# A graph network on one core: SyncE's column by halves, node numbers loaded ahead, sums copied by ScalarE

## The chip, the cores and the metric

One Trainium2 chip, one of its cores. The metric is the device time of one execution in microseconds (us). The engines are PE (TensorE), DVE (VectorE), ACT (ScalarE), Pool (GpSimd) and SP (SyncE), each with its own instruction stream; they meet through semaphores. SP computes nothing here and issues transfers, as ACT and Pool do beside their work.

## What is computed

Two layers of message passing over N = 12500 nodes and E = 200000 edges with D = 128 features, all float32. The edges are sorted by their target `dst`; `src` is random.

```python
# layer 0
msg = relu(concat([x[src], edge_attr]) @ W_msg + b_msg)
mean_msg = segment_sum(msg, dst) / max(counts, 1)
h = layer_norm(concat([x, mean_msg]) @ W_upd + b_upd) * gamma + beta
x = layernorm(x + relu(h + x))
# layer 1
hW = gelu(layer_norm(x)) @ W_conv
agg = segment_sum(hW[src] * dinv[src] * dinv[dst], dst)   # with self loops
f = layer_norm(x + agg + b_conv)
x = layernorm(x + x + gelu(gelu(f @ W1 + b1) @ W2 + b2))
```

## The kernel before

**Tiling.** The edges are cut into 391 groups of 512 (128 partitions by J = 4 edges), the nodes into 25 batches of 512 (the first has 212). Since each node has 16 edges on average, a batch's sums are complete about 16 groups after those of the batch before (`PACE` = 16). A preparation phase computes `table0` = x times the upper half of `W_msg` into DRAM, sorts the indices into tiles and clears `sums`. Then `together(0)` runs the edges and nodes of layer 0 side by side and writes `table1`, and `together(1)` does so for layer 1, with a barrier of all engines between them.

**A group.** Pool gathers 4 columns (j = 0 to 3) of 128 table rows, one indirect DMA each, into one of 8 slots of `got` (L585). It may do so when the slot's former group, k - 8, has been used and when ACT has laid the indices (`lay_indices`, L607, six steps ahead). In layer 0 the rows are added to the product of the edge features (`add`, L782), ACT applies relu (L729), and PE sums the messages by target with a one-hot matrix (L761) into a window of 64 nodes, which DVE adds to `sums` (`flush`, L789). In layer 1 the gathered rows go to PE directly.

**Columns that Pool leaves out.** In each round of 16 groups, group 15 is special. In layer 1 three of its columns are not gathered: ACT (two thirds) and DVE copy single columns of `table_t`, the transposed table that lies in SBUF (`fill`, L696), by node numbers that each loads into registers from `xs` (L690), and PE transposes them back. In both layers, from group 31 on, its column 0 is not gathered by Pool either: SP issues 128 DMAs of one row each into `single`, 8 at each of 16 steps (`fetch_single`, L640, after a load of 8 numbers from `xs_sp`, L634), waits at the end until all have landed (L643), tells ACT (L644), and ACT copies `single` into its slot (`put_single`, L652). The next round's first row waits for that copy. The numbers in `xs_sp` (24 x 128 words, 4 bytes each, from places in `src` that don't adjoin) come by one DMA at the start of layer 0 (L624). Those in `xs` come by three small DMAs a round, issued by SP in layer 1 after waits for ACT and DVE (`next_column`, L672, L659).

**A batch of nodes.** Its stages ("hops" -5 to 14) are spread over some 20 steps between the group stages of all engines, at fixed places written out by `run_together`: at step t an engine first runs its group stages, each at its own lag, then the hops that fall on t. Engines run their streams in order, so a wait holds whatever stands behind it. `copy_sums` (L950, L1138) moves the batch's sums on DVE when the last flush is in; SP loads x1 for layer 1 one step before that (L1132), and stores the results (L1052, L1073, L1239). The place of a hop's step in its round is `READY + 1 + hop * 12 // 14` with `READY` = 9.

## Time and profile before

| | us |
|---|---|
| median of 3 runs | 3924.97 (3924.61 to 3925.42) |
| the profiled execution | 3922.27 |
| its span, first to last instruction | 3919.7 |
| Pool busy in it | 2867.7 |
| PE busy | 2464.9 |
| DVE busy | 1822.5 |
| ACT busy | 1611.6 |

Busy time leaves out the issue of DMAs and the work of an engine's sequencer (registers, loads of a number, semaphores), so SP has none and Pool's idle is partly its own dispatch. "x3010" in a row is a count. In a row of the timeline the numbers are start and duration in us, and the bracket holds the idle time of the engine before it and what ended it. In a row of waits they are the total, the number of waits and the longest. The first gather of layer 0 starts at 73.11 us, the first of layer 1 at 2032.86 us.

### The profile page before, as it was taken

Reading aid. Unit: us, or ns where it says so; the run is one execution under the profiler, and the core shown is the slowest. Engines: PE = TensorE matmul, PEld = TensorE weight load, DVE = VectorE, ACT = ScalarE, POOL = GpSimd, SP = SyncE. Lnnn points to the kernel's source line nnn. Section 1 sums busy time; section 2 is a strip of 40 time slices with the busy share of each in tenths; the row PEclk is TensorE's granted clock in tenths of the full one; section 3 lists DMA queues with packets and bytes.
Section 4 is the critical chain, followed back from the end, with each engine's and each line's share of the span. In section 5 each row is a group of like instructions: output and inputs, shape, how many; then the busy total and the mean of one; then the engine's idle time right before and its main releaser. Section 6 shows DMA issues by size and latency. Waiting matters only on the chain. (4 is left out here: it accounts for less than half of the span.)

```text
span 3919.7 us, 98345 instructions
## 1 busy us (share of the span) xinstructions
PE 2464.9 (63%) x15223; PEld 2202.5 (56%) x15223; DVE 1822.5 (46%) x8268; ACT 1611.6 (41%) x8430; POOL 2867.7 (73%) x3023
## 2 busy tenths in 40 slices
PE   5777777767776777676744565555555555554555
PEld 5766666666766666666634454444444444443454
DVE  4445544554455445544543444444444434444443
ACT  2333333333333333333334455445545544554452
POOL 4777777777777777777747777777777777777774
PEclk8878778878777777788865556556555655655566
DMA  7444444444444444444422222222222222222221
GB/s 185 116 114 119 119 121 114 118 119 121 114 116 119 121 116 116 119 122 116 116 65 57 63 61 61 66 61 61 63 63 61 60 64 62 60 62 63 59 60 47
DMA packets 206298, 356.72 MB, mean 91 GB/s; under 512 B 76699, under 2 KB 84646, under 8 KB 205589
## 3 DMA queue, kind: packets, MB, share of 16 engines
q0 software_dynamic: 96320, 197.46, 19.9%
q10 hardware_dynamic: 58798, 104.82, 9.2%
q1 hardware_dynamic: 50470, 48.43, 4.1%
q14 instruction: 684, 5.60, 0.5%
q8 instruction: 26, 0.43, 0.0%
HBM read 324.84 MB, written 25.60 MB: 89 GB/s over the span
## 5 line engine op out<-in xcount | busy, mean ns | idle before, releaser
L585 POOL DMA_INDIRECT both_got<-table,both_idx x3010 | 2843.1, 945 | 996.1 <-issue 880.2
L761 PE MATMUL both_window<-both_hot,both_got 128*128 128x64 f32 x3128 | 667.2, 388 | 744.8 <-DVE sums L789 320.1
L761 PEld LDWEIGHTS both_window<-both_hot,both_got 128*128 128x128 f32 x3128 | 623.9, 297 | 811.1 <-DVE both_hot L772 473.8
L696 ACT COPY both_cols_t<-table_t 128x1 f32 x6144 | 653.3, 187 | 367.2 <-issue 363.1
L729 ACT ACTIVATE both_msg<-both_msg 128x512 f32<-128x512 f32 x391 | 246.2, 630 | 916.1 <-DVE both_msg L782 905.9
L761 PE MATMUL both_window<-both_hot,both_msg 128*128 128x64 f32 x3128 | 463.3, 298 | 247.6 <-issue 179.0
L782 DVE TENSOR_TENSOR both_msg<-both_ps_p,both_got 128x512 f32<-128x512 f32 x391 | 269.8, 690 | 725.4 <-DMA both_got<-table,both_idx 517.5
L761 PEld LDWEIGHTS both_window<-both_hot,both_msg 128*128 128x128 f32 x3128 | 443.3, 219 | 277.7 <-issue 203.1
L742 PE MATMUL both_ps_p<-wm,both_eaT 128*128 128x128 f32 x3128 | 505.7, 315 | 0.0
L696 DVE COPY both_cols_t<-table_t 128x1 f32 x3072 | 368.7, 154 | 235.4 <-issue 232.8
L742 PEld LDWEIGHTS both_ps_p<-wm,both_eaT 128*128 128x128 f32 x3128 | 473.8, 231 | 0.0
L789 DVE TENSOR_TENSOR sums<-both_window,sums 128x64 f32 x782 | 175.6, 225 | 613.0 <-PE both_window L761 386.8
L735 PE MATMUL both_ps_e<-ident,both_ea 128*128 128x128 f32 x1564 | 302.4, 325 | 140.3 <-ACT both_eaT L725 129.7
L772 DVE TENSOR_TENSOR both_hot<-rel,both_fixed 128x256 f32<-128x256 f32 x782 | 322.1, 412 | 136.8 <-issue 119.8
L725 ACT COPY both_eaT<-both_ps_e 128x512 f32<-128x512 f32 x391 | 227.5, 582 | 192.6 <-PE both_ps_e L735 190.5
L735 PEld LDWEIGHTS both_ps_e<-ident,both_ea 128*128 128x128 f32 x1564 | 206.0, 164 | 164.8 <-ACT both_eaT L725 118.7
L607 ACT COPY both_idx<-srci 128x4 int32 (+1 forms) x782 | 148.3, 190 | 163.0 <-DMA both_got<-table,both_idx 82.5
L846 ACT ACTIVATE both_n_sd<-both_n_mv,one_eps 128x4 f32<-128x4 f32 (+1 forms) x125 | 36.3, 291 | 435.0 <-DVE both_n_mv L837 420.3
L1141 DVE TENSOR_TENSOR both_z<-both_x,both_fixed 128x512 f32<-128x512 f32 (+1 forms) x25 | 17.2, 686 | 249.0 <-DMA both_x<-x_dram 249.0
L874 ACT ACT_TABLE_LOAD x100 | 128.3, 1283 | 1.7
L1214 PE MATMUL both_ps_z<-both_w,both_fT 128*128 128x128 f32 (+1 forms) x800 | 115.5, 287 | 5.9 <-ACT both_fT L1203 5.9
L959 PE MATMUL both_ps_t<-ones_row,both_cr 1*128 1x1 f32 (+1 forms) x200 | 49.4, 364 | 105.2 <-ACT both_cr L915 104.3
(135 smaller groups left out, 2174.3 us busy)
## 6 DMA issues: line engine op xcount, KB each, us to landing
both_ea<-in_edge_attr ACTq DMA_DIRECT2D x390, 256.0 KB
both_single<-table SPq DMA_DIRECT2D x5888, 0.5 KB
both_got<-table,both_idx POOLq DMA_INDIRECT x3010
xb<-in_x SPq DMA_DIRECT2D x24, 256.0 KB, 6.6
table<-tb SPq DMA_DIRECT2D x24, 256.0 KB, 3.6
both_xb<-in_x SPq DMA_DIRECT2D x24, 256.0 KB
x_dram<-both_x SPq DMA_DIRECT2D x24, 256.0 KB
table<-both_u SPq DMA_DIRECT2D x24, 256.0 KB
```

The lines of the kernel that those rows point to most:

```text
L585: pool.indirect_dma_start(out=got[:, s, j, :], out_offset=None, in_=table, in_offset=bass.IndirectOffsetOnAxis(ap=idx[:, s, j:j + 1], axis ...
L607: act.copy(idx[:, s, :], srci[:, bass.ds(se.item(i, k), 1), :].rearrange("p a j -> p (a j)")).then_inc(idx_ok, 1)
L696: copied = act.copy(to, row_of) if eng is act else dve.tensor_copy(to, row_of)
L725: act.copy(eaT[:, k % 2], ps_e[:]).then_inc(ea_c, 1)
L729: act.activation(msg[:, k % 4], msg[:, k % 4], ACT.Relu).then_inc(relu_ok, 1)
L735: last = pe.transpose(ps_e[:, j, :], ea[:, k % 4, j, :], ident[:])
L742: last = pe.matmul(ps_p[k % 2][:, j, :], eaT[:, k % 2, j, :], wm[:, 1, :], start=True, stop=True)
L761: last = pe.matmul(win_sum[k % 2], rows, hot[:, k % 4, j, :], start=(j == 0), stop=(j == J - 1))
L772: dve.tensor_tensor(hot[:, k % 4], spread(at, [P, J, WINDOW]), spread(win_at.unsqueeze(1), [P, J, WINDOW]), ALU.is_equal).then_inc(hot_ok, 1)
L782: dve.tensor_tensor(msg[:, k % 4], ps_p[k % 2][:], got[:, s], ALU.add).then_inc(add_ok, 1)
L789: dve.tensor_tensor(to, win_sum[k % 2], to, ALU.add).then_inc(flushed, 1)
L874: act.activation(table_of[:, at:at + 1], one_eps[0:1, 0:1], function)
```

## The change

SP's column moves from group 15 to group 7 of each round (`SHIFT` = 8) and is put in place in two halves of 64 rows: each half has its own semaphores, ACT waits for them itself and copies the half (`put_half`), and SP, which no longer waits for its rows or signals, waits before a half's first row only for ACT's copy of that half a round earlier. Numbers live in one tile `xs` of four partitions: the first row is loaded in layer 0 at the step where it is first needed, with a wait right behind it, and the three others (the columns of ACT and DVE) by three DMAs of 24 x 128 words each at SP's step 376 of layer 0, after its last single; `first_columns` and `next_column` are gone, and `fill` reads its numbers at an address that moves with the round. ACT copies the sums of all batches but the last (`copier`), waiting for `flushed` in both layers; the bias in layer 1 is added by DVE in a step of its own. `flush` loads its base without a bounds assertion.

```diff
-        xs_sp = sb("xs_sp", [1, OWN_GROUPS, P], I32)
+        xs = sb("xs", [1 + COLS, OWN_GROUPS, P], I32)
...
             got_used = add_ok if layer == 0 else seg_ok
 
             if own is not None:
-                xs = sb(L + "xs", [1, COLS, P], I32, ph)
                 cols_t = sb(L + "cols_t", [P, BUFS, P], F32, ph)
-                xs_in = [sem(f"xs_in{c}") for c in range(COLS)]
                 filled_act, filled_dve, col_t = sem("filled_act"), sem("filled_dve"), sem("col_t")
                 turn_fill_act, turn_fill_dve = sem("turn_fill_act"), sem("turn_fill_dve")
...
                 single = sb(L + "single", [P, D], F32, ph)
-                single_in, single_ok, single_put = [sem(f"single_in{r}") for r in range(4)], sem("single_ok"), sem("single_put")
+                half_in = [[sem(f"half_in{h}{r}") for r in range(2)] for h in range(2)]
+                half_put = [sem(f"half_put{h}") for h in range(2)]
                 numbers_in = sem("numbers_in")
 
             def has_single(k):
 
-                return by_sp and k % PACE == PACE - 1 and 1 <= k // PACE < OWN_GROUPS
+                return by_sp and k % PACE == PACE - 1 - SHIFT and k // PACE >= 1
+
+            def single_count(i, k):
+
+                return own_group(i, k)
...
 
+            def numbers(eng, rows, column, group):
+
+                at = src[0:OWN_GROUPS * PACE * GROUP].rearrange(
+                    "(a m g p j) -> g j a m p", a=1, g=PACE, p=P, j=J)[group, column]
+                with nc.allow_non_contiguous_dma("the indices of columns that Pool leaves out"):
+                    eng.dma_start(xs[rows:rows + 1], at).then_inc(numbers_in, 16)
+
             def load_numbers(i, k):
 
-                if layer == 0 and not is_loop(i) and k == 4:
-                    numbers = src[0:OWN_GROUPS * PACE * GROUP].rearrange(
-                        "(a m g p j) -> g j a m p", a=1, g=PACE, p=P, j=J)[PACE - 1]
-                    with nc.allow_non_contiguous_dma("the indices of single columns"):
-                        sp.dma_start(xs_sp[:], numbers[0]).then_inc(numbers_in, 16)
+                if layer == 0 and not is_loop(i) and k == (OWN_GROUPS - 1) * PACE + SHIFT:
+                    for c in range(COLS):
+                        numbers(sp, 1 + c, J - COLS + c, PACE - 1)
 
             def fetch_single(i, k):
 
-                if not is_loop(i) and not 1 <= k // PACE < OWN_GROUPS:
+                m, first = own_group(i, k + SHIFT), SP_ROWS * ((k + SHIFT) % PACE)
+                if not is_loop(i) and not 1 <= m < OWN_GROUPS:
                     return
-                m, first = own_group(i, k), SP_ROWS * (k % PACE)
-                if layer == 0 and not is_loop(i) and k == PACE:
+                if layer == 0 and not is_loop(i) and k + SHIFT == PACE:
+                    numbers(sp, 0, 0, PACE - 1 - SHIFT)
                     sp.wait_ge(numbers_in, 16)
-                at = xs_sp[0:1, bass.ds(m, 1), first:first + SP_ROWS].rearrange("a m r -> a (m r)")
+                at = xs[0:1, bass.ds(m, 1), first:first + SP_ROWS].rearrange("a m r -> a (m r)")
                 nodes = nc.values_load_multi_w_load_instructions(
                     at, engines=[sp.engine], min_val=0, max_val=N - 1,
                     skip_runtime_bounds_check_because="the indices are those of nodes")[1]
-                if first == 0 and (is_loop(i) or k >= 2 * PACE):
-                    sp.wait_ge(single_put, m - 1)
+                h = first // HALF
+                if first % HALF == 0 and (is_loop(i) or m >= 2):
+                    sp.wait_ge(half_put[h], m - 1)
                 for r, node in enumerate(nodes):
-                    sp.dma_start(single[first + r:first + r + 1, :], table[bass.ds(node, 1), :]).then_inc(single_in[r % 4], 16)
-                if k % PACE == PACE - 1:
-                    for r in range(4):
-                        sp.wait_ge(single_in[r], m * (16 * P // 4))
-                    sp.sem_inc(single_ok, 1)
-
-            def put_single(i, k):
+                    sp.dma_start(single[first + r:first + r + 1, :], table[bass.ds(node, 1), :]
+                                 ).then_inc(half_in[h][r % 2], 16)
+
+            def put_half(h, i, k):
 
                 if not has_single(k):
                     return
-                act.wait_ge(single_ok, own_group(i, k))
+                m, rows = single_count(i, k), slice(h * HALF, (h + 1) * HALF)
+                for r in range(2):
+                    act.wait_ge(half_in[h][r], m * (16 * HALF // 2))
                 after(act, turn_act, got_used, se.done(i, k - SLOTS))
-                act.copy(got[:, k % SLOTS, 0, :], single[:]).then_inc(single_put, 1)
-
-            def load_column(m, c):
-
-                first = (m * PACE + PACE - 1) * GROUP
-                at = src[bass.ds(first, GROUP)].rearrange("(a p j) -> j a p", a=1, j=J)[J - COLS + c]
-                with nc.allow_non_contiguous_dma("the indices of one column"):
-                    sp.dma_start(xs[:, c, :], at).then_inc(xs_in[c], 16)
-
-            def first_columns():
-                for c in range(COLS):
-                    load_column(0, c)
-
-            def next_column(i, k):
-
-                c = complete(k)
-                if c is None or not is_loop(i) and k // PACE >= OWN_GROUPS - 1:
-                    return
-                m = own_group(i, k)
-                sp.wait_ge(filled_act, m * COLS + (c + 1))
-                sp.wait_ge(filled_dve, m * COLS + (c + 1))
-                load_column(m + 1, c)
+                act.copy(got[rows, k % SLOTS, 0, :], single[rows, :]).then_inc(half_put[h], 1)
 
             def fill(eng, i, k):
...
                     c, mine = n // CHUNKS, [o for o in range(COLS * CHUNKS) if filler(o) is eng and o // CHUNKS == n // CHUNKS]
                     if n == mine[0]:
-                        after(eng, turn, xs_in[c], (m + 1) * 16)
                         if is_loop(i) or k // PACE * COLS + c >= BUFS:
                             after(eng, turn, col_t, m * COLS + (c + 1 - BUFS))
                     first = n % CHUNKS * CHUNK
+                    at = xs[1 + c:2 + c, bass.ds(m, 1), first:first + CHUNK].rearrange("a m r -> a (m r)")
                     nodes = nc.values_load_multi_w_load_instructions(
-                        xs[0:1, c, first:first + CHUNK], engines=[eng.engine], min_val=0, max_val=N - 1,
+                        at, engines=[eng.engine], min_val=0, max_val=N - 1,
                         skip_runtime_bounds_check_because="the indices are those of nodes")[1]
                     for r, node in enumerate(nodes):
...
                 dve.tensor_tensor(msg[:, k % 4], ps_p[k % 2][:], got[:, s], ALU.add).then_inc(add_ok, 1)
 
             def flush(i, k):
-                first = dve.value_load(base_i[0:1, bass.ds(se.item(i, k), 1)], min_val=0, max_val=N)
+                first, = nc.values_load_multi_w_load_instructions(
+                    base_i[0:1, bass.ds(se.item(i, k), 1)], engines=[dve.engine], min_val=0, max_val=N,
+                    skip_runtime_bounds_check_because="the bases are those of nodes or N")[1]
                 dve.wait_ge(seg_ok, se.done(i, k))
                 se.reuse(dve, flushed, i, k, 1)
...
                 stages = {"sp": [], "pool": [(0, gather)], "act": [(-AHEAD, lay_indices)],
                           "pe": [(0, segment)], "dve": [(-1, one_hot), (1, flush)]}
                 if own is not None:
-                    stages["sp"] = [(-2, next_column)]
                     stages["act"] = stages["act"] + [(-1, put_columns), (-3, lambda i, k: fill(act, i, k))]
                     stages["pe"] = stages["pe"] + [(-2, turn_column)]
                     stages["dve"] = stages["dve"] + [(-3, lambda i, k: fill(dve, i, k))]
             if by_sp:
-                stages["sp"] = stages["sp"] + [(0, load_numbers), (-EARLY, fetch_single)]
-                stages["act"] = [(-2, put_single)] + stages["act"]
-            return stages, gathers_end, flushed, counted, seg_ok, first_columns
+                stages["sp"] = stages["sp"] + [(-EARLY, fetch_single), (0, load_numbers)]
+                stages["act"] = [(-3, lambda i, k: put_half(0, i, k)),
+                                 (-1, lambda i, k: put_half(1, i, k))] + stages["act"]
+            return stages, gathers_end, flushed, counted, seg_ok, numbers_in if by_sp else None
 
 
...
 
-            def copy_sums(i, k):
-                part = part_of(i, k)
-                summed(dve, turn_dve, i, k)
-                st.reuse(dve, e["conv"], i, k, 1)
-                dve.tensor_copy(aS[:, :, 0:part], nodes_of(sums, st.item(i, k), part)).then_inc(e["aS"], 1)
+            def copy_sums(eng, i, k):
+                if eng is not copier(i, k):
+                    return
+                part = part_of(i, k)
+                summed(eng, turn_dve if eng is dve else turn_act, i, k, flushed)
+                st.reuse(eng, e["conv"], i, k, 1)
+                to, sums_of = aS[:, :, 0:part], nodes_of(sums, st.item(i, k), part)
+                (dve.tensor_copy(to, sums_of) if eng is dve else act.copy(to, sums_of)).then_inc(e["aS"], 1)
+
+            def add_bias(i, k):
+                part = part_of(i, k)
                 dve.wait_ge(e["x_in"], st.done(i, k, 16))
                 st.reuse(dve, e["nrm"], i, k, 1)
                 dve.tensor_tensor(z[0:part], x1[0:part], spread(bias_at[0:part].unsqueeze(1), [part, J, D]),
...
                     "pe": [(1, conv), (5, transpose_n), (7, up), (9, down)],
-                    "dve": [(0, copy_sums), (2, residual), (4, norm2), (11, twice), (13, norm3)]}, \
+                    "dve": [(0, lambda i, k: copy_sums(dve, i, k)), (0, add_bias), (2, residual), (4, norm2), (11, twice), (13, norm3)]}, \
                 ended, weights, weights_ready
...
             dve.tensor_copy(base_i[:], least[0:1, :]).then_inc(done, 1)
 
-        def node_part(layer, ph, sem, st, summed, vector_at, keep=False, own=None):
+        def copier(i, k):
+
+            return dve if not is_loop(i) and k == BATCHES - 1 else act
+
+        def node_part(layer, ph, sem, st, summed, vector_at, flushed, keep=False, own=None):
...
-                stages, gathers_end, flushed, counted, seg_ok, first_columns = edge_stages(
+                stages, gathers_end, flushed, counted, seg_ok, numbers_in = edge_stages(
                     layer, ph, sem, se, win_at, own, True)
 
-                def summed(eng, turn, i, k):
+                def summed(eng, turn, i, k, which=counted):
 
                     groups = GROUPS if not is_loop(i) and k == BATCHES - 1 else (i + k) * PACE + READY
-                    after(eng, turn, flushed if eng is dve else counted, groups)
-
...
+
+                nodes, ended, weights, weights_ready = node_part(layer, ph, sem, st, summed, vector_at, flushed,
                                                                      layer == 0, own)
                 with nc.Block() as block:
                     @block.sync
                     def _(_):
-                        if own is not None:
-                            first_columns()
                         weights()
                         run_together(sp, stages["sp"], nodes["sp"])
                         ended()
+                        if layer == 0:
+                            sp.wait_ge(numbers_in, 16 * (1 + COLS))
 
                     @block.gpsimd
```

## Rows read from the trace of the kernel before

**Rows 1.** The page, part 5: GpSimd's gathers.
```profile
L585 POOL DMA_INDIRECT both_got<-table,both_idx x3010 | 2843.1, 945 | 996.1 <-issue 880.2
```

**Rows 2.** Windows, L585 alone: layer 0. Window, GpSimd busy (count), TensorE clock, DMA.
```profile
73.00:1997.20 1924.20, 1454.46 (x1541) 0.79 0.43 117
```

**Rows 3.** Timeline: first and last gathers of both layers, and layer 0's last add.
```profile
73.11 1.12 POOL L585 DMA_INDIRECT both_got<-table,both_idx  x1 [32.75 <-ACT both_idx L607]
...
1996.19 0.94 POOL L585 DMA_INDIRECT both_got<-table,both_idx  x1 [0.30 <-issue]
...
1998.72 0.69 DVE L782 TENSOR_TENSOR both_msg<-both_ps_p,both_got 128x512 f32<-128x512 f32 x1 [3.83 <-DMA both_got<-table,both_idx]
...
2032.86 0.94 POOL L585 DMA_INDIRECT both_got<-table,both_idx  x1 [35.73 <-ACT both_idx L607]
...
3878.65 0.94 POOL L585 DMA_INDIRECT both_got<-table,both_idx  x1 [0.30 <-issue]
```

**Rows 4.** GpSimd's waits from 3300 to 3880 us, and the timeline around 3325 us.
```profile
POOL both_got L585 <- ACT both_idx L607: 17.2, 22, 2.2
...
3312.19 0.69 DVE L1141 TENSOR_TENSOR both_z<-both_x,both_fixed 128x512 f32<-128x512 f32 x1 [16.16 <-DMA both_x<-x_dram]
...
3324.16 0.30 ACT L652 COPY both_got<-both_single 128x128 f32<-128x128 f32 x1 [4.32 <-SPq L644]
...
3325.36 0.94 POOL L585 DMA_INDIRECT both_got<-table,both_idx  x1 [1.72 <-ACT both_idx L607]
```

**Rows 5.** SyncE's waits, 300 to 1800 us (layer 0): total, times, longest.
```profile
SPq L640 <- ACT both_got L652: 65.9, 18, 4.3
```

**Rows 6.** SyncE's waits, 2400 to 3300 us (layer 1).
```profile
SPq L643 <- DMA both_single<-table: 13.4, 12, 1.5
```

**Rows 7.** SyncE's timeline over one round of 16 groups in layer 1.
```profile
2710.92 0.57 SPq L659 DMA_DIRECT2D both_xs<-in_src  x1
2712.67 27.39 SPq L640 DMA_DIRECT2D both_single<-table  x48
...
2787.72 0.57 SPq L659 DMA_DIRECT2D both_xs<-in_src  x1
```

**Rows 8.** Lines L690, L634, L1088: durations min/median/max in ns, first and last start.
```profile
L690 ACTq TENSOR_LOAD <-both_xs x768: 537/547/997, 2034.1 to 3834.1; - x192
...
L634 SPq TENSOR_LOAD <-xs_sp x187: 684/698/1257, 2404.2 to 3295.4; - x187
...
L1088 ACT COPY sums<-both_ps_t x25: 583/1107/1128, 183.5 to 2029.7; 128x512 f32 x21, 128x512 f32<-128x512 f32 x3, 128x212 f32<-128x212 f32 x1
```

**Rows 9.** ACT's waits over the same round, 2712.7 to 2789.5 us.
```profile
ACT both_n_sd L846 <- DVE both_n_mv L837: 13.3, 1, 13.3
```

**Rows 10.** Start of layer 0: timeline, with SyncE's wait in the list of waits.
```profile
72.53 1.01 SPq L624 DMA_DIRECT2D xs_sp<-in_src  x1
...
91.52 0.69 DVE L782 TENSOR_TENSOR both_msg<-both_ps_p,both_got 128x512 f32<-128x512 f32 x1 [18.22 <-DMA both_got<-table,both_idx]
...
102.78 0.69 DVE L782 TENSOR_TENSOR both_msg<-both_ps_p,both_got 128x512 f32<-128x512 f32 x1 [2.06 <-PE both_ps_p L742]
...
108.32 0.69 DVE L782 TENSOR_TENSOR both_msg<-both_ps_p,both_got 128x512 f32<-128x512 f32 x1 [0.77 <-issue]
...
SPq L634 <- DMA xs_sp<-in_src: 9.7, 1, 9.7
```

**Rows 11.** Windows, all engines: busy time (count), TensorE clock, DMA share, GB/s.
```profile
77.00:84.00 7.00, 4.44 (x24) 3.85 (x23) 0.00 (x0) 0.59 (x1) 5.45 (x6) 0.74 1.94 29
```

**Rows 12.** DMA queues, 73 to 84 us: packets, MB, share of 16 engines.
```profile
q1 hardware_dynamic: 3050, 0.01, 84.4%
```

**Rows 13.** Timeline near the end of layer 0: u of batch 22.
```profile
1902.79 0.69 DVE L1068 TENSOR_TENSOR both_u<-both_h,dinv 128x512 f32<-128x512 f32 x1
```

**Rows 14.** Timeline: adds of the first and the fourth of four groups.
```profile
1936.38 0.69 DVE L782 TENSOR_TENSOR both_msg<-both_ps_p,both_got 128x512 f32<-128x512 f32 x1 [4.21 <-DMA both_got<-table,both_idx]
...
1950.43 0.67 DVE L782 TENSOR_TENSOR both_msg<-both_ps_p,both_got 128x512 f32<-128x512 f32 x1
```

39 lines of the change are left out of this document (23 added, 16 removed).

## The prediction

> **What bounds the kernel now.** I read the page's busy shares first, then GpSimd's own rows, then what stands outside them. GpSimd (Pool) is the busiest engine, with 2843.1 us in the 3010 indirect gathers of L585, 73% of the span; the 880.2 us of "issue" idle between them are its own dispatch [rows 1]. A gather costs a pitch of 1.249 us: the 1541 of layer 0 [rows 2] start from 73.11 to 1996.19, that is 1923.08 us for 1540 pitches [rows 3]. Layer 1 has the other 1469; 1468 pitches make 1833.5 us, and its first and last start are 3878.65 - 2032.86 = 1845.8 us apart [rows 3]. The rest of the span is 73.1 us of preparation, 35.7 us of Pool's idle between the layers, and 41 us after the last gather. Only 12.3 us inside the two layers are neither gathers nor these.
>
> Where are they? Pool's waits after 3300 us give 17.2 us to "ACT both_idx" in 22 holes of up to 2.2 us [rows 4]. Every gather shows 0.3 us of idle, so 22 x 0.3 = 6.6 of that is plain dispatch and 10.6 us are real: seven long holes, one for each 16 groups, like the one at 3325.36, 1.72 us with 1.42 beyond the usual [rows 4]. The chain behind it is in the same rows: x1 lands late and DVE stands 16.16 us; ACT, late for that reason, waits 4.32 us more for SyncE's single column, lays the next indices late, and Pool runs dry. Behind all of it is SyncE. In layer 0 it waits for ACT once in 16 groups (65.9 us over 18) [rows 5]; in layer 1 it waits for nothing but its own last rows to land (13.4 us, 12 times) [rows 6]. Its round there takes 2787.72 - 2710.92 = 76.8 us from one issue of L659 to the same issue one round on [rows 7], where Pool needs 60 x 1.249 = 74.9. SyncE falls behind 1.9 us a round until the slack is used up, and then sets the pace: that is why the holes begin only after 3300 us.
>
> **The change, part by part.** *Pool's gathers*: 23 singles a layer and 72 columns before and after, so 3010 x 1.249 us stay. Nothing here shortens the bound itself; what can be won are the holes.
>
> *SyncE in layer 1*: the three issues of L659 go. From the start of one to the next row's issue it is 1.75 us (2710.92 to 2712.67) [rows 7], of which 0.70 is the load of numbers that stays [rows 8] and some 0.2 its register work: 3 x 0.85 = 2.5 us. The wait for landing goes too: 13.4 / 12 = 1.1 us [rows 6]. 76.8 - 2.5 - 1.1 = 73.2 us, under Pool's 74.9 even if the terms are half too large. The halves also give SyncE two steps more before ACT needs a buffer back. I take all seven holes: **-10.5 us**; bounds 0 (another wait fills them) and -12.3 (all that is not gathers).
>
> *ACT in layer 1*: per 16 groups it takes over the copy of the sums (1.11 us, by ACT's own 128x512 copy with a strided side) and a second put (0.30, as the one in [rows 4]), and its 32 loads of numbers get a moving address: 0.70 us where it is 0.55 now, by SyncE's loads of that kind [rows 8], with 0.1 for a register operation. 1.1 + 0.3 + 32 x 0.25 = 9.4 us at most. In one round ACT stands 13.3 us for DVE alone [rows 9], and that is the very lateness that goes. On the path it costs 0; without this cover it would be up to 9 us a round. DVE gives up its copy and pays 0.25 for 16 loads, some 3.4 us net, beside 10 us and more of standing for x1: 0. ACT's new wait for `flushed` has the next indices queued behind it, by some 4 us out of the six steps (30 us) that they are laid ahead: 0.
>
> *`flush`* loads its base without the assertion behind it, on DVE's sequencer, which has time between the groups; PE and DVE wait for two semaphores of a single where they waited for one: 0.
>
> *Layer 0's start*: SyncE asks for the same 3072 numbers at the same moment, and x of batch 0 now stands behind that wait; Pool's slots cover eight groups: 0. The last batch's sums stay on DVE, so both layers end in the chains of now (35.7 and 41 us): 0.
>
> *The numbers of the three columns* are the large term: three DMAs of 3072 words of 4 bytes, issued near the end of layer 0. The kernel before has one such DMA, at 72.53 us. SyncE's wait for it ends late, and DVE's first add comes at 91.52 after 18.22 us for its gathers [rows 10]. Meanwhile the DMA engines are full and move 29 GB/s from 77 to 84 us [rows 11], where 117 is usual [rows 2]; 3050 of its packets lie within 73 to 84 us [rows 12]. Gathers issued meanwhile are held until it ends, 0.9 us before the add: 90.6. Issue to landing was 18.1 us, less 2.5 for a plain landing (last gather 1996.19 to its add 1998.72 [rows 3]) is 15.6 us each; three in a row are 2.5 + 46.8 = 49.3 us. The lower bound is the packets' own 11 us each: 35.5.
>
> When? They follow the store of u of batch 22, whose source is ready at 1903.5 [rows 13]. So they start near 1904.1, when Pool begins group 372 (75 gathers before the layer's last). Pool may go on through group 379, since the slot of group k waits for the add of group k - 8: 31 gathers, to 1942.5. Add 372 comes at 1904.1 + 49.3 + 0.9 = 1954.3 and the indices 1.5 us later: Pool stands 1955.8 - 1942.5 = **+13.3 us**. By the lower bound it stands 0.
>
> Then 18 more adds have to be caught up while Pool finishes, which leaves 57.7 us for them. After the hold at the start three steps took 11.3 us and two more 5.5 [rows 10]; a batch's node work stretches three steps to 14.05 us [rows 14], 5.7 more than three of 2.77. Three slow steps, 15 at 2.77 and one batch: 58.5, excess 0.8. All 18 at the mean of the five, 3.36: 66, excess 8.5. I take **+2.5**, nearer the first, since the slow steps come once.
>
> The Trainium skill ("DMA: Bandwidth & Descriptors", section "Queues, rings and completion order") says that each DMA engine takes turns between its queues, packet by packet; by that the gathers would slip in between the words, and the numbers would cost Pool nothing (case (a) below). The same section says that a completion is written only after every earlier write of its engine, in whatever queue; with that the trace agrees, in gathers that land when the words have.
>
> **Sum**, against the profiled execution's 3922.27 us: -10.5 + 13.3 + 2.5 = 3927.6. The median of the runs is 2.7 above the profiled time, so 3930.3, rounded to 3930.5.
>
> **Rivals.**
> (a) *The numbers are hidden.* For it: the hold at the start ran beside four edge loads of 256 KB, and its packets were through in 11 us; up to some 37 us of hold Pool feels nothing. The time is 3925.0 - 10.5 = 3914.5. Against it: full engines at 29 GB/s.
> (b) *Slower: the catching up sets the end of layer 0.* Same hold, but a step takes more. From 3.2 us a step on, the excess passes 5.1 us and the time 3932.8; at the 3.75 of the first three steps [rows 10] it is 73 us for the 18, excess 15.5, and 3943. For it: the mean of five is 3.36. Against it: TensorE is rested after the hold.
> (c) *The seven holes stay*, since ACT takes SyncE's place with its moved loads. It decides from 13 us more a round, 0.35 us a load. Without a hold 3925, with it 3941. Against it: the 13.3 us of ACT's standing.
> (d) *SyncE's pace doesn't change*, its put waits being as long as what goes: as (c).
>
> **How the numbers follow.** The held case as summed, ending within 3920 and 3933: 0.42; (b) 0.32; (a) 0.20; (c) and (d) together 0.06. A measurement of this kernel tells 0.2%, 7.9 us, from no change. Faster, under 3917.1: (a) and 0.03 of the held case, 0.23. Same: the rest of the held case and half of (c) and (d), 0.42. Slower, over 3932.8: (b) and the other half, 0.35. The range goes from just under (a), 3913, to (b)'s 3943; the likeliest case's own is 3920 to 3933.
>
> **What would show it.** Layer 1: no hole of Pool over 1.3 us beyond its dispatch, DVE no longer standing 10 us and more for x1, and a wait of SyncE in each round. Layer 0: from 1906 to 1954 a dip to some 40 GB/s, no add of DVE in it, and one stand of Pool from 1942.5. If that stand is missing, (a) holds; if it is 13 us and Pool's idle between the layers has also grown from 35.7 us, (b) does. Another pitch than 1.249 us, or another number of gathers, would make all of this wrong.

## The result, and the profile of the changed kernel

| | before | after |
|---|---|---|
| median, us | 3924.78 (3923.76 to 3925.42, 8 runs) | 3913.32 (3908.26 to 3918.47, 8 runs) |
| ratio to before | | 0.9971, 95% interval [0.996, 0.9982] |
| the profiled execution | 3922.27 | 3918.47 |
| its span | 3919.7 | 3916.5 |

The kernel became 11.5 us faster by the medians, 0.3%; 3930.5 had been forecast, which is slower than before, with 3913 to 3943 as the range. The runs of the changed kernel lie 10 us apart where those before lie within 1.7.

The page of the changed kernel, part 5, the gathers (before: [rows 1]):

```profile
L590 POOL DMA_INDIRECT both_got<-table,both_idx x3010 | 2840.5, 944 | 996.7 <-issue 898.6
```

The same 3010 gathers take the same time. So the difference lies in what is not a gather, and the gathers' start times divide it (us, profiled executions; before by [rows 3]):

| | before | after | difference |
|---|---|---|---|
| first gather | 73.1 | 72.9 | -0.2 |
| first to last gather of layer 0 | 1923.1 | 1922.7 | -0.4 |
| last of layer 0 to first of layer 1 | 36.7 | 47.9 | +11.2 |
| first to last gather of layer 1 | 1845.8 | 1833.1 | -12.7 |
| last gather to the end of the span | 41.0 | 39.9 | -1.1 |
| span | 3919.7 | 3916.5 | -3.2 |

**Layer 1.** Pool's waits from 3300 to 3880 us, whole, and then SyncE's from 2400 to 3300 us (columns: total, times, longest):

```profile
POOL both_got L590 <- issue: 139.4, 457, 0.3
POOL both_got L590 <- PE both_window L752: 1.5, 5, 0.3
POOL both_got L590 <- ACT both_idx L612: 0.3, 1, 0.3
```

```profile
SPq L652 <- ACT both_got L663: 37.9, 12, 3.6
SPq L1242 <- DVE both_o L874: 1.0, 3, 0.4
```

No wait of Pool is longer than 0.3 us, its plain dispatch: the seven holes of [rows 4] are gone. SyncE now waits once a round for ScalarE, 37.9 / 12 = 3.2 us, where it waited for nothing but its own rows [rows 6]. Its work is thus 74.9 - 3.2 = 71.7 us a round. DVE's wait for x1, 16.16 us before the hole in [rows 4], does not occur at all from 3300 to 3880 us.

**The end of layer 0.** SyncE's timeline, then windows with all engines (busy time and count of PE, PEld, DVE, ACT and Pool, TensorE's granted clock, DMA share, GB/s), then DVE's timeline, additions alone, where the first row is group 371's:

```profile
1901.94 0.38 SPq L1070 DMA_DIRECT2D table<-both_u  x1
1902.37 25.18 SPq L628 DMA_DIRECT2D xs<-in_src  x3
```

```profile
1912.00:1930.00 18.00, 6.59 (x33) 5.66 (x31) 1.27 (x4) 3.47 (x6) 13.73 (x15) 0.50 1.09 57
1930.00:1950.00 20.00, 11.35 (x56) 10.26 (x54) 3.99 (x12) 3.69 (x9) 15.12 (x17) 0.50 1.05 84
1950.00:1965.00 15.00, 12.39 (x61) 11.85 (x62) 3.32 (x9) 4.34 (x8) 11.34 (x13) 0.50 0.53 149
```

```profile
1908.41 0.69 DVE L774 TENSOR_TENSOR both_msg<-both_ps_p,both_got 128x512 f32<-128x512 f32 x1 [6.17 <-DMA both_got<-table,both_idx]
1923.34 0.69 DVE L774 TENSOR_TENSOR both_msg<-both_ps_p,both_got 128x512 f32<-128x512 f32 x1 [13.66 <-DMA both_got<-table,both_idx]
1932.17 0.69 DVE L774 TENSOR_TENSOR both_msg<-both_ps_p,both_got 128x512 f32<-128x512 f32 x1 [7.57 <-DMA both_got<-table,both_idx]
1934.71 0.69 DVE L774 TENSOR_TENSOR both_msg<-both_ps_p,both_got 128x512 f32<-128x512 f32 x1 [1.27 <-DMA both_got<-table,both_idx]
1944.78 0.69 DVE L774 TENSOR_TENSOR both_msg<-both_ps_p,both_got 128x512 f32<-128x512 f32 x1 [8.10 <-PE both_ps_p L732]
...
2011.65 0.69 DVE L774 TENSOR_TENSOR both_msg<-both_ps_p,both_got 128x512 f32<-128x512 f32 x1 [1.10 <-PE both_ps_p L732]
```

```profile
1995.60 0.95 POOL L590 DMA_INDIRECT both_got<-table,both_idx  x1 [0.30 <-issue]
2043.48 0.94 POOL L590 DMA_INDIRECT both_got<-table,both_idx  x1 [46.94 <-ACT both_idx L612]
```

The DMA engines are full until 1950, as forecast. But groups go on arriving: four additions came in the 36.4 us after the first row, one in 9.1 us, where the forecast had none until 1954. Three of the four had waited for their gathers; the last waited for TensorE, and TensorE 5.85 us for edge features, whose loads come late as well. Pool never stood in layer 0 (last fence: its last gather is where it was before, 1996.19 in [rows 3]), though it came near: group 386 began at 1971.9, 2.9 us after the addition that emptied its slot, where in the kernel before this distance is never under 21 us. What came instead is lateness: the last addition is at 2011.65, 16 us after the last gather, where it was 2.5 [rows 3]. That makes Pool's idle between the layers 46.94 us in place of 35.73.

### The profile page after: what moved, and what is told of

The parts are those of the page before. It is cut to its first block and busy times, and to the rows that moved or that the text cites. A ratio compares the mean times of both kernels' runs of the same rounds, so it can differ in the third digit from the quotient of the medians.

```text
span 3916.5 us, 97481 instructions
## 1 busy us (share of the span) xinstructions
PE 2493.2 (64%) x15223; PEld 2228.3 (57%) x15223; DVE 1773.2 (45%) x8220; ACT 1675.2 (43%) x8525; POOL 2865.1 (73%) x3023
## 5 line engine op out<-in xcount | busy, mean ns | idle before, releaser
L752 PE MATMUL both_window<-both_hot,both_got 128*128 128x64 f32 x3128 | 686.5, 394 | 822.7 <-DVE both_hot L763 334.5
L752 PEld LDWEIGHTS both_window<-both_hot,both_got 128*128 128x128 f32 x3128 | 637.1, 302 | 892.6 <-issue 427.5
L752 PE MATMUL both_window<-both_hot,both_msg 128*128 128x64 f32 x3128 | 479.3, 305 | 314.3 <-DVE both_hot L763 157.7
L752 PEld LDWEIGHTS both_window<-both_hot,both_msg 128*128 128x128 f32 x3128 | 454.6, 224 | 351.1 <-DVE both_hot L763 179.3
L757 PE MATMUL both_window<-both_hot,ones_bf 128*1 128x64 bf16 x1564 | 115.2, 198 | 0.0
```

The lines of the kernel that those rows point to most:

```text
L752: last = pe.matmul(win_sum[k % 2], rows, hot[:, k % 4, j, :], start=(j == 0), stop=(j == J - 1))
```

## The experiments

Times are medians with the lowest and highest; ratios are to runs of the kernel before on the same chip. The kernels of each table under 1 and 4 ran on one chip, as `sums_dve` did with those of 4, and `sums_tt` with those of 3 and `heavy_sp`.

**1. When the numbers are asked for.** `spread`: the three number DMAs at separate steps of layer 0. The other two place only one or two of them where the change has three.

```
-                if layer == 0 and not is_loop(i) and k == (OWN_GROUPS - 1) * PACE + SHIFT:
+                if layer == 0 and not is_loop(i):
                     for c in range(COLS):
-                        numbers(sp, 1 + c, J - COLS + c, PACE - 1)
+                        if k == (14, 22, 30)[c]:    # late1: (14, 22, 376); late2: (14, 376, 376)
+                            numbers(sp, 1 + c, J - COLS + c, PACE - 1)
```

> The changed kernel with the three column-number DMAs moved from SyncE's step 376 of layer 0 to its steps 14, 22 and 30, one at a time. Theory A (the three DMAs hold back the other transfers for 50 us near the end of layer 0, and the groups that have to be caught up stretch the layer's end): the idle of GpSimd between the layers goes from 46.9 us back to about 35.7, layer 1 stays at 1833.1 us between its first and last gather, the run-to-run spread of 10 us shrinks to under 2, and the median is about 3907 us. Theory B (the layer's end grew because ACT now copies the sums and two halves): the idle between the layers stays near 47 and the median near 3913.

> One of the three DMAs stays at step 376, the other two at steps 14 and 22. Theory A: a hold of about 17 us delays adds by up to 14 us, and the 18 groups left take it back: idle between the layers 35.7 to 37, median 3907 to 3908. If any late DMA costs the same, whatever its length, 3913.

> Two of the three DMAs stay at step 376. Theory A: a hold of about 33 us, nearly all taken back by the end: idle between the layers 36 to 41, median 3907 to 3910. Linear in the number of DMAs would be 3911.

| | median, us | ratio | last gather of layer 0 to first of layer 1 |
|---|---|---|---|
| `spread` | 3909.36 (3909.07 to 3910.3) | 0.9957 [0.9943, 0.997] | 36.5 |
| `late1` | 3908.72 (3907.72 to 3909.0) | 0.9955 [0.9939, 0.997] | 36.8 |
| `late2` | 3908.66 (3908.45 to 3910.63) | 0.9956 [0.9941, 0.9971] | 37.9 |

With one or two DMAs the lateness costs 0.3 and 1.4 us; only the third makes it a matter of up to 11. Asked for apart, they cost nothing. The scatter of the runs falls from 10 us to 1.2, but that alone shows little: the kernel before, which has none of the three, scatters by 7.7 us on this chip. The cost of the preloading was one of time and place, not of the bytes.

**2. All four number DMAs at the start.** `early4`: the three stand ahead of the first row's, and SyncE waits for all four.

```
                 if layer == 0 and not is_loop(i) and k + SHIFT == PACE:
+                    for c in range(COLS):
+                        numbers(sp, 1 + c, J - COLS + c, PACE - 1)
                     numbers(sp, 0, 0, PACE - 1 - SHIFT)
-                    sp.wait_ge(numbers_in, 16)
+                    sp.wait_ge(numbers_in, 16 * (1 + COLS))
```

> All four DMAs of numbers in a row at the very start of layer 0, none later. If the hold is complete, as the prediction took it (65 us in which no gather lands), GpSimd stands about 27 us from 113 us on, and the time is near 3934. If it leaks (in the changed kernel six groups of gathers landed during the 50 us), GpSimd stands 5 to 12 us and the time is 3912 to 3919. The idle between the layers is 35.7 us in both cases.

One run: 3925.77 us. Pool's timeline, DVE's additions beside it, and what TensorE and SyncE did meanwhile:

```profile
140.25 0.94 POOL L590 DMA_INDIRECT both_got<-table,both_idx  x1 [0.30 <-issue]
158.34 0.94 POOL L590 DMA_INDIRECT both_got<-table,both_idx  x1 [17.16 <-ACT both_idx L612]
```

```profile
90.24 0.69 DVE L774 TENSOR_TENSOR both_msg<-both_ps_p,both_got 128x512 f32<-128x512 f32 x1 [18.65 <-DMA both_got<-table,both_idx]
...
123.92 0.69 DVE L774 TENSOR_TENSOR both_msg<-both_ps_p,both_got 128x512 f32<-128x512 f32 x1 [2.04 <-issue]
155.87 0.69 DVE L774 TENSOR_TENSOR both_msg<-both_ps_p,both_got 128x512 f32<-128x512 f32 x1 [29.56 <-issue]
```

```profile
70.81 51.84 SPq L628 DMA_DIRECT2D xs<-in_src  x4
...
146.10 0.24 SPq L902 DMA_DIRECT2D both_xb<-in_x  x1
...
152.35 0.67 PE L916 MATMUL both_ps_t<-ident,both_xb 53*128 53x53 f32 x4 [26.85 <-DMA both_xb<-in_x]
```

Here Pool did stand, by 16.9 us beyond its pitch, between the two numbers expected; but neither theory has its cause. The additions go on while the four DMAs are under way, six from 90.24 to 123.92. Then TensorE stands 26.85 us for x of the first batch, and with it all that comes behind in its order, so that 32 us pass without an addition. SyncE could ask for this x only at 146.10, behind its own wait for the numbers; in the changed kernel, where it waits for one DMA, it does so at 92.29. Gathers were moved all the while: Pool's queue carried 0.95 MB from 126 to 143 us, as much as 14 gathers ask for (128 rows of 512 bytes each). So this run does not measure how long full DMA engines hold back gathers: its stand is the price of what was queued behind SyncE's wait.

It does settle another point. The forecast took the 18 us before the first addition [rows 10] for the time until the words had landed. Here four times the words are in the queue, and the first addition comes at 90.24 all the same (91.52 in the kernel before).

**3. The suspected cost doubled, and the kernel again.** `six`: `for c in range(2 * COLS)`, the last three into rows of their own, and a wait for all. `after_again`: the changed kernel.

> The changed kernel with the suspected cost doubled: six DMAs of 3072 words in a row where it has three (the last three fetch the same numbers into other rows, unused), and layer 1 waits for all six. Theory C (the words leave room for about one group of gathers in 8 us, so Pool does not stand, but the groups of the last part of layer 0 are added late and have to be caught up at some 4.5 us each): the hold is 100 us, from 1904 to 2004, in which 12 groups are added and Pool runs eight groups ahead, just to where it would have to stand. Eight groups and the batch then take 36 us after the last gather, so the idle between the layers is 60 to 75 us and the time 3925 to 3940. Rival (the hold is no leak but a stop that only looks open, and Pool stands once its slots are full): Pool stands some 50 us, 3955 to 3975. Rival (the lateness between the layers has another cause, and is a matter of the run): 3908 to 3919.

> The changed kernel unchanged, for its profile alone: its runs lie between 3908 and 3918.5 us, and the profiled one was at the upper end. Theory C (what differs from run to run is how many groups are left to catch up when the numbers have landed, and how long each takes): the difference of this profiled run from the first, whatever it is, is found in the idle of Pool between the layers (47 us in the first run), with the same stretches of both layers within 1.5 us. Rival: it is found in the pitch of the gathers, or in layer 1.

`six` took 3925.24 us (3921.49 to 3931.76), ratio 1.0 [0.999, 1.001]; `after_again` 3910.92 (3907.28 to 3911.08). Both came out as expected: in `six` Pool stood once, by 2 us, and then for 59.7 between the layers (first fence); in `after_again` both layers' stretches are within 0.1 us of the first run's (1922.8 and 1833.1), and 10.0 of the 11.2 us between the two spans are the idle between them, 36.94 in place of 46.94 (second fence). The rest is a first gather 0.8 us earlier and an end 0.4 us shorter.

```profile
1987.45 0.94 POOL L590 DMA_INDIRECT both_got<-table,both_idx  x1 [2.25 <-ACT both_idx L612]
2056.85 0.94 POOL L590 DMA_INDIRECT both_got<-table,both_idx  x1 [59.73 <-ACT both_idx L612]
```

```profile
2032.77 0.94 POOL L590 DMA_INDIRECT both_got<-table,both_idx  x1 [36.94 <-ACT both_idx L612]
```

Why the same kernel differs by 10 us shows in `after_again`'s additions, of which the fifth (group 375) and the last stand here, and in its window:

```profile
1939.76 0.69 DVE L774 TENSOR_TENSOR both_msg<-both_ps_p,both_got 128x512 f32<-128x512 f32 x1 [5.90 <-PE both_ps_p L732]
...
2000.56 0.69 DVE L774 TENSOR_TENSOR both_msg<-both_ps_p,both_got 128x512 f32<-128x512 f32 x1 [1.10 <-PE both_ps_p L732]
```

```profile
1950.00:1965.00 15.00, 13.19 (x98) 12.52 (x96) 6.94 (x27) 4.82 (x9) 11.34 (x13) 0.89 0.35 102
```

Group 375 was added 5.0 us earlier (0.8 of it because the whole layer began earlier), and the other 15 steps took 60.8 us, 4.05 each, where the first run had 66.9, 4.46 each. In both runs TensorE's granted clock is about 0.50 (1.2 GHz) in the hold; from 1950 to 1965 it is 0.50 in the first run and 0.89 in this one, with 61 and 98 matmuls. So 4 us come from the hold and 6 from the steps behind it, in a stretch where the clock differed and TensorE was busy 12.4 and 13.2 of the 15 us. That the clock is the cause of the 6 was not tested apart.

**4. The parts of the change alone.** `halves_alone`: the changed kernel, but the columns' numbers are loaded each round by SyncE. `preload_alone`: the kernel before with the numbers preloaded. `light_sp`: the kernel before, with one load of 16 numbers at every second step.

```
# halves_alone, against the changed kernel: load_column, first_columns and next_column are kept as before
-                    at = xs[1 + c:2 + c, bass.ds(m, 1), first:first + CHUNK].rearrange("a m r -> a (m r)")
...
+                        xs_c[0:1, c, first:first + CHUNK], engines=[eng.engine], min_val=0, max_val=N - 1,
# preload_alone, against the kernel before: those three functions go
-                if layer == 0 and not is_loop(i) and k == 4:
+                if layer == 0 and not is_loop(i) and k in (4, 14, 22, 30):
...
# light_sp, against the kernel before
+                if k % 2 == 0:
+                    fetch_rows(i, k, m, first)
...
-                at = xs_sp[0:1, bass.ds(m, 1), first:first + SP_ROWS].rearrange("a m r -> a (m r)")
+                at = xs_sp[0:1, bass.ds(m, 1), first:first + 2 * SP_ROWS].rearrange("a m r -> a (m r)")
```

> The changed kernel with its halves and ScalarE's copy of the sums, but the columns' numbers are loaded in each round by SyncE's DMAs, as before; nothing is preloaded at the end of layer 0. Theory A (SyncE's round in layer 1 is too long by 1.9 us, and whatever takes that much off it ends the holes): the landing wait's 1.1 us go and SyncE puts off nothing more, so its round is 76.8 - 1.1 = 75.7 us, 0.8 over Pool's 74.9; over 24 rounds that is 19 us of drift, which its lead of some six steps (28 us) takes up. Few holes or none: layer 1 takes 1833 to 1837 us, the idle between the layers is the 36.5 us of a kernel without the late numbers, and the time 3909 to 3914 us. Rival (the preloading is what wins): layer 1 stays at 1845.8 us and the time at 3925.

> The kernel before with one part of the change: the columns' numbers are preloaded, at four separate steps of layer 0, and SyncE's three DMAs a round go; single rows, its wait for their landing and the copy of the sums stay as before. Theory A: the round is 76.8 - 2.5 = 74.3 us, under Pool's 74.9. No holes; layer 1 takes 1833 to 1836 us, the time is 3909 to 3914. Rival (the halves, or the sums on ScalarE, win): 3925, with the holes where they were.

> The kernel before with none of the three parts of the change: only SyncE's loads of node numbers are halved in number, 16 numbers at every second step in place of 8 at each. Its round gets shorter by 8 loads of 0.70 us if a load of 16 costs what one of 8 does, so 76.8 - 5.6 = 71.2 us. Theory A (the length of SyncE's round is the whole cause): the holes go, layer 1 takes 1833 to 1836 us, the time is 3909 to 3914. Rival (it matters which wait or which engine puts the column in place, not the length of the round): 3925. If a load of 16 numbers costs twice one of 8, the round stays and so does the time, and DVE still stands for x1.

| | median, us | ratio | layer 0, layer 1 (first to last gather) |
|---|---|---|---|
| `halves_alone` | 3907.05 (3906.44 to 3907.27) | 0.9956 [0.9939, 0.9973] | 1922.8, 1832.9 |
| `preload_alone` | 3913.89 (3912.88 to 3914.33) | 0.9971 [0.9961, 0.9982] | 1925.6, 1838.5 |
| `light_sp` | 3912.68 (3909.56 to 3914.32) | 0.9968 [0.9956, 0.9979] | 1925.9, 1837.8 |

Each takes the long holes away. `light_sp` has no part of the change, so the length of SyncE's round is enough of a cause. The halves, with ScalarE's copy, gain 18 us without any preloading; no other kernel here is faster than that by more than the 3 us by which one program differs between chips (experiment 6). The other two stay 6 to 7 us behind, in both layers, though SyncE waits again in each round of both. SyncE's waits in `light_sp` (first fence) and `preload_alone` (second), 2400 to 3300 us:

```profile
SPq L676 <- DVE both_cols_t L700: 23.1, 12, 2.3
```

```profile
SPq L639 <- ACT both_got L651: 27.4, 11, 2.7
```

What these two have in common against `halves_alone` is that VectorE copies the sums. That is the next question.

**5. Who copies the sums.** `sums_dve`: `spread` with VectorE as the copier in each batch; it ran beside the three above. `sums_tt`: the same as a tensor_tensor operation. `sums_act`: the kernel before with only the copy moved to ScalarE.

```
 def copier(i, k):
-    return dve if not is_loop(i) and k == BATCHES - 1 else act
+    return dve
...
-                (dve.tensor_copy(to, sums_of) if eng is dve else act.copy(to, sums_of)).then_inc(c["aS"], 1)
+                dve.tensor_tensor(to, sums_of, sums_of, ALU.max).then_inc(c["aS"], 1)     # sums_tt only
```

> The kernel named spread (the numbers asked for at separate steps) with the sums copied by VectorE, as before the change, in place of ScalarE. Theory A: neither engine is on the path, so the time is that of spread, 3909.4, within 1 us. Rival (ScalarE's copy lets VectorE do its adds sooner and that is part of the win): 3912 to 3916, with VectorE's busy time back at 1822 us from 1773 us.

> The kernel named sums_dve, with VectorE's copy of the sums written as the maximum of the sums with themselves, a tensor_tensor operation with the same result. In sums_dve the copy and Pool's gather never ran through each other: a gather that the copy (0.62 us) met 0.21 to 0.5 us after its start lasted 0.1 to 0.4 us longer, by just the time until the copy's end. Theory B (the copy holds an SBUF port that Pool's gather needs, and an operation with two tensors does not hold it for writes): the delays go, and the time is that of spread, 3909.4, within 2 us. Rival (any work of VectorE of 0.6 us at this place delays Pool, or the sums come later to TensorE and the delay comes from there): 3914 to 3918, as sums_dve.

> The kernel before with the third part of the change alone: ScalarE copies the sums, all else stays. Theory A with B (the holes come from SyncE's round of 76.8 us, and VectorE's copy of the sums costs Pool some tenths of a us each in which it meets a gather): the seven holes stay, since SyncE has as much to do as before; the small delays, together some 2.3 us of layer 1 and 0.4 us of layer 0, go. Layer 1 takes 1843 to 1846 us, the time is 3921 to 3925. Rival (the copy at VectorE is what makes the chain of x1 late, so the holes go with it): 3908 to 3914.

| | median, us | ratio | layer 0, layer 1 |
|---|---|---|---|
| `sums_dve` | 3917.51 (3914.07 to 3918.66) | 0.9982 [0.9972, 0.9991] | 1928.3, 1835.7 |
| `sums_tt` | 3926.49 (3924.27 to 3929.71) | 1.0005 [0.9995, 1.0014] | 1937.9, 1838.5 |
| `sums_act` | 3922.03 (3919.74 to 3924.57) | 0.9994 [0.9984, 1.0003] | 1922.8, 1845.8 |

Two expectations failed and one held. `sums_dve` was to equal `spread`; it is 8 us slower than `spread` and 10.5 slower than `halves_alone` beside it. Its timeline, and then that of `sums_tt`:

```profile
1070.24 0.62 DVE L948 COPY both_aS<-sums 128x512 f32 x1 [0.16 <-issue]
1070.31 1.36 POOL L590 DMA_INDIRECT both_got<-table,both_idx  x1 [0.30 <-issue]
```

```profile
1074.22 1.07 DVE L948 TENSOR_TENSOR both_aS<-sums 128x512 f32 x1 [0.16 <-issue]
1074.32 1.79 POOL L590 DMA_INDIRECT both_got<-table,both_idx  x1 [0.30 <-issue]
```

A gather that starts under the copy lasts 1.36 us, not 0.94 (up to 1.39 elsewhere), and one that starts under the tensor_tensor 1.79 (up to 1.87). In both rows it ends 0.8 us after VectorE's operation does (1070.31 + 1.36 = 1071.67 against 1070.86; 1076.11 against 1075.29). In the kernel before the copy falls later in a gather, and costs less:

```profile
2238.92 1.17 POOL L585 DMA_INDIRECT both_got<-table,both_idx  x1 [0.30 <-issue]
2239.34 0.62 DVE L1138 COPY both_aS<-sums 128x512 f32 x1 [0.20 <-issue]
```

There the gather ends 0.13 us after the copy (2240.09 against 2239.96). Read one by one, the 50 copies of `sums_dve` and the 50 of the kernel before fall into these kinds, by where they start (where they meet a gather at all):

- 0.05 to 0.5 us before a gather starts: the gather ends 0.8 us after the copy's end.
- Within 0.04 us of its start: the gather keeps its 0.94 us, and the copy itself lasts up to 0.71 us in place of 0.62.
- 0.05 to 0.2 us after its start, or 0.6 us and more: no delay of the gather.
- 0.23 to 0.51 us after its start: the gather ends 0.12 or 0.13 us after the copy's end.

So the place of the copy within the gather decides. In `sums_dve` these delays sum to 5.5 us in layer 0 and 2.6 in layer 1, which is its distance from `spread`; in `preload_alone` they are 1.3 and 4.3 us, in `light_sp` 1.5 and 3.5. In `spread`, `halves_alone` and the changed kernel no gather meets such a copy (nine gathers of `spread` are lengthened by 0.05 to 0.12 us, under another operation of VectorE).

The Trainium skill ("SBUF — State Buffer", section "Who interferes with whom") says that VectorE and GpSimd share a pair of ports by an exclusive lock, which a copy can take in its two-port modes, and whoever comes first keeps for its whole instruction. The rows agree in kind: either can hold up the other, and the first two gathers, which came later, ended 0.8 us behind VectorE's operation. They do not agree with a gather that keeps the ports for its whole duration, since in the last fence the gather came first and was delayed all the same, and a copy that starts with a gather is held up by only 0.1 us. The same section expects an operation with two inputs from SBUF to block only GpSimd's reads; I had taken from this that `sums_tt` would be free, and it cost twice as much. Its delays lie in the first part of a gather alone: a tensor_tensor that starts 0.51 us after a gather leaves it at 0.94 us, where a copy at the same place makes it 1.25. That would fit a gather that first reads and then writes, which no run here shows directly.

`sums_act` came out as expected: the small delays go and eight holes of 1.3 to 1.7 us stay, 12.5 us in place of 10.5, so layer 1 takes 1845.8 us as before. While SyncE's round sets layer 1's pace, what delays Pool less is only taken back as a longer hole.

**6. SyncE's round made longer.** `heavy_sp`, `two_loads` and `every_step`: `spread` with a second load of SyncE in layer 1.

```
+                if layer == 1 and k % 2 == 0:          # every_step: layer == 1
+                    nodes = nodes[0:4] + nc.values_load_multi_w_load_instructions(
+                        at[:, 4:8], engines=[sp.engine], min_val=0, max_val=N - 1, ...)[1]
```

> The kernel named spread with more work for SyncE: it loads eight numbers once more at every second step of layer 1, 8 x 0.70 us and some register work, 6.8 us a round. SyncE is busy 71.7 us of a round in the changed kernel, so its round gets 78.5 us where Pool needs 74.9. Theory A (a round of SyncE over Pool's sets the pace of layer 1 once the lead is used up): 3.6 us a round over 23 rounds is 83 us, less a lead of some 30 to 40 us: layer 1 is 40 to 55 us longer, with a long hole of Pool in each of the later rounds, and the time is 3945 to 3965. Rival (SyncE does not set the pace; the holes had to do with the columns' waits): 3909 to 3912.

> The kernel named spread with one more load of SyncE at every second step of layer 1, this time one that is used: the last four of the eight numbers are taken from it. The extra load in heavy_sp was not in its trace, its result being unused, so heavy_sp was spread again. The trace has 8 loads more in a round, 0.55 to 0.70 us each and 0.05 of register work, 4.8 to 6 us; SyncE's busy time is 71.7 us of a round, so its round gets 76.5 to 77.7 us where Pool needs 74.9. Theory A: 1.6 to 2.8 us a round over 23 rounds is 37 to 64 us, less a lead of some 35 us as in the kernel before (its holes began after 16 rounds at 1.9 us a round): layer 1 is 5 to 30 us longer than spread's, with holes of Pool once a round in the last rounds, and the time is 3912 to 3938. Rival (SyncE's round does not set the pace): 3906 to 3909.4, no holes.

> The kernel two_loads with the extra load of SyncE at every step of layer 1 in place of every second. In two_loads the eight loads of a round (0.30 us each) took up the whole wait that SyncE had in spread, 3.2 us a round, so its round was 75.0 us, just Pool's, and no hole came. With sixteen the round gets 75.0 + 3.2 = 78.2 us where Pool needs 74.9. Theory A (SyncE's round over Pool's sets the pace once its lead is used up): 3.3 us a round over 23 rounds is 76 us, less a lead of 30 to 40 us: layer 1 is 35 to 45 us longer, with a hole of Pool of some 3 us in each round of the later half, and the time is 3942 to 3953. Rival (SyncE's round does not set the pace): 3906 to 3910, no holes.

`heavy_sp` took 3906.26 us (3905.83 to 3907.63), but from 2400 to 3300 us its trace has 193 loads of numbers where `spread`'s has 192, and not half as many again: the load without a use was left out, and the run is `spread` a second time. It shows that one program on another chip differs by 3 us, so medians of different chips are not compared closer than that. `two_loads` took 3907.03 (3906.08 to 3907.92): its extra loads were 0.30 us each, below the expected range, which brought the round to just Pool's, and SyncE's wait to nothing:

```profile
SPq L653 <- ACT both_got L668: 0.8, 3, 0.3
```

`every_step` took 3948.67 (3946.49 to 3950.66), ratio 1.0054 [1.0037, 1.007]. Its list of Pool's waits, 2060 to 3880 us, and a hole:

```profile
POOL both_got L590 <- issue: 405.9, 1331, 0.3
POOL both_got L590 <- ACT both_idx L612: 60.8, 69, 2.7
```

```profile
3684.34 0.94 POOL L590 DMA_INDIRECT both_got<-table,both_idx  x1 [0.31 <-issue]
3687.85 0.94 POOL L590 DMA_INDIRECT both_got<-table,both_idx  x1 [2.57 <-ACT both_idx L612]
```

Layer 1 takes 1874.9 us, 41.4 more than its pitches, with 26 holes of 0.7 to 2.4 us from 2901.7 on. SyncE's round is some 78.4 us, and 3.5 us a round from 2033 to 2901 is an estimated 40 us of lead used up before the first hole. That a round of SyncE longer than Pool's brings the holes is shown from both sides.

## Why the prediction was wrong

**What bounds the kernel** held: 3010 gathers at an unchanged pitch, and holes made by SyncE's round (experiments 4 and 6).

**SyncE in layer 1** held in kind: no hole, a wait in each round. The round's work is 71.7 us, against 73.2 by its terms. The gain was -12.7 where -10.5 was taken and -12.3 was the bound. The step read only the seven long holes; most of the rest, some 1.9 us, are small delays, six of 0.1 to 0.25 us before 2840 us and a few between the holes, in gathers that meet VectorE's copy. These the change removes by moving the copy, not by SyncE's round.

**ACT and DVE** at 0: ScalarE's part cost nothing, and its loads stayed at 0.55 us, where 0.70 was forecast, with a register operation of 0.05 in place of 0.1. But moving the copy was not worth 0 either. "DVE gives up its copy ...: 0" is a failed step: it weighed only the engines' time, not what the copy does to Pool. With the holes gone the copy's engine is worth 8 us (`sums_dve` against `spread`, and the same by the lengthened gathers). Before, it could not be seen, since the holes took it back (`sums_act`).

**The numbers of the three columns: +13.3** is the step that failed. It took the hold for complete, from one DMA at the start of layer 0, during which nothing landed [rows 10, 11]. The engines were as full as forecast, but a group was added about every 9 us, so Pool never had to wait for a slot: 0 in place of 13.3. The row did not carry the step: in `early4`, with four such DMAs in a row, the first addition comes at the same time as with one. So the gathers of that row did not land because the words had, as the forecast read it, and the row is no evidence for the rule of completion order that it quoted beside it. What holds it back until then is not known. Rival (a) described Pool rightly, and its chance, 0.20, was too low; that its 3914.5 lies near the measured 3913.3 is in part luck, since it has no lateness between the layers. The rule of turns between queues (the Trainium skill, "DMA: Bandwidth & Descriptors", section "Queues, rings and completion order") was quoted and put aside for the row at the start of layer 0; the groups that were added in the hold, four in 36.4 us, agree with it.

**The catching up: +2.5** was mis-sized: +11.2 in the profiled run, +1.2 in `after_again`. A step took 4.46 and 4.05 us, over the 3.36 of the mean and even the 3.75 of (b). "TensorE is rested after the hold" was no argument against (b): in the hold its clock fell to 0.50 and in the slower run stayed there 15 us longer.

**The sum** with what was measured is -12.7 + 0 + 11.2 - 1.1 - 0.6 = -3.2 us for the profiled span, and by the second run's idle some 10 us better. The two profiled runs, 3918.47 and 3907.28, differ by that idle; that it makes the scatter of the other runs too is likely but not shown. None of (a) to (d) holds whole: (a) has Pool right, (b) the lateness.

## What to carry to other kernels

A full DMA engine does not mean that other queues stand still: before a hold is costed as a stop, look whether anything of the others lands in it, and cost the backlog that it leaves apart from the stop. Then look at what is queued behind the engine that waits for the transfers: in `early4` that alone cost 17 us. Here transfers of single words were best asked for one at a time, far from a point where everything behind them has to be drained; three in a row cost up to 11 us, three apart none. When one engine's pace fills in the gaps of another, a second cost (here a copy that delays the gathers) is invisible until the first is gone, so look for it in the duration of single instructions, not in the sums of waits.

## What the runs showed of the hardware that was not expected

- VectorE's 128x512 f32 copy from SBUF to SBUF (0.62 us) lengthens a GpSimd gather from 0.94 to as much as 1.39 us, by where in the gather it falls; a tensor_tensor of the same size, 1.07 us, to 1.87. The gather ends 0.8 us after an operation that it started under, and 0.12 us after a copy that started 0.23 to 0.51 us into it.
- A load of register values cost SyncE 0.30 us for 4 numbers, 0.69 for 8 and 1.15 for 16.
- Three DMAs of 3072 words held SyncE's own issue for 25.18 us, and six for 81.77, so what stands behind them on that queue is asked for later too.
- Left open: what holds the first addition of layer 0 back until 88 to 92 us, with one number DMA as with four, and whether TensorE's clock or something else sets the 4.05 or 4.46 us of a catching-up step.
